# A four-layer gated residual kernel: the group normalisation moves from ScalarE to VectorE

### Which function is being tuned?

```python
def _gn(v, G=32, eps=1e-5):                  # per sample and group of 32 channels
    g = v.reshape(B_, H_, W_, G, C_ // G)
    m = mean(g, axis=(1, 2, 4)); s = var(g, axis=(1, 2, 4))
    return ((g - m) / sqrt(s + eps)).reshape(v.shape)

def conv(coeffs, W, b, threshold):
    gate = sigmoid(einsum('bcnd,ed->bcne', coeffs, W) + b)
    gated = coeffs * gate
    return where(abs(gated) < threshold, 0.0, gated)

x = x + conv(_gn(x), W, b, threshold)        # four times
```

### Which lines change?

The four normalising operations of each chunk, one per sample, are issued by VectorE as a multiply and an add with a scale and a shift per partition. In the main loop they stand between gating and statistics. ScalarE keeps its other work in the same order. VectorE's program gets the waits that ScalarE's had and one for the high part of the chunk whose buffer is overwritten.

```diff
--- before.py
+++ after.py
@@ -247,18 +247,6 @@
                 act.wait_ge(gated_ready, i + 1)
                 nc.scalar.activation(banks[:, i % tiles, :], gated[:, i % 2, :], ACT.Abs).then_inc(magnitudes, 1)
 
-            def normalise(j):
-                b = batch_of[j]
-                act.wait_ge(spread, b + 1)
-                if j >= NORM_RING:
-                    act.wait_ge(gated_ready, j - NORM_RING + 1)
-                for s in range(SAMPLES):
-                    col = j % tiles * SAMPLES + s
-                    last = nc.scalar.activation(
-                        of_sample(normed[:, j % NORM_RING, :], s), of_sample(xs[:, j % X_RING, :], s), ACT.Identity,
-                        scale=coef[:, b % 2, 0, col:col + 1], bias=coef[:, b % 2, 1, col:col + 1])
-                last.then_inc(normed_ready, 1)
-
             def high_part(j):
                 act.wait_ge(normed_ready, j + 1)
                 if j >= N_RING:
@@ -269,22 +257,17 @@
             sum_piece(0)
             sum_piece(1)
             for k in range(0, tiles, 2):
-                normalise(k)
                 high_part(k)
                 if k + 2 < tiles:
                     sum_piece(k + 2)
-                normalise(k + 1)
                 high_part(k + 1)
                 if k + 2 < tiles:
                     sum_piece(k + 3)
             for j in range(tiles, NORM_LEAD):
-                normalise(j)
                 high_part(j)
             act.wait_ge(params, 32)
             for i in range(total):
                 gate(i)
-                if i + NORM_LEAD < total:
-                    normalise(i + NORM_LEAD)
                 magnitude(i)
                 if i + NORM_LEAD < total:
                     high_part(i + NORM_LEAD)
@@ -334,6 +317,20 @@
                 nc.vector.transpose(coef[:, b % 2, :, :],
                                     coef_turned[:, b % 2, :].unsqueeze(2).to_broadcast([P, 2, TURN]))\
                     .then_inc(spread, 1)
+
+            def normalise(j):
+                b = batch_of[j]
+                dve.wait_ge(spread, b + 1)
+                if j >= NORM_RING:
+                    dve.wait_ge(gated_ready, j - NORM_RING + 1)
+
+                    dve.wait_ge(hi_ready, j - NORM_RING + 1)
+                for s in range(SAMPLES):
+                    col = j % tiles * SAMPLES + s
+                    last = nc.vector.tensor_scalar(
+                        of_sample(normed[:, j % NORM_RING, :], s), of_sample(xs[:, j % X_RING, :], s),
+                        coef[:, b % 2, 0, col:col + 1], coef[:, b % 2, 1, col:col + 1], ALU.mult, ALU.add)
+                last.then_inc(normed_ready, 1)
 
             def low_part(j):
                 dve.wait_ge(hi_ready, j + 1)
@@ -383,6 +380,8 @@
                 scale_piece(k)
                 scale_piece(k + 1)
                 spread_coef(k // 2)
+                normalise(k)
+                normalise(k + 1)
                 for q in (k, k + 1):
                     low_piece(q)
                 for q in (k, k + 1):
@@ -404,6 +405,7 @@
             aggregate(tiles // 2)
             spread_coef(tiles // 2)
             for j in range(tiles, NORM_LEAD):
+                normalise(j)
                 low_part(j)
             for j in range(2 * tiles, STAT_LEAD):
                 statistics(j)
@@ -412,6 +414,8 @@
                 if j < total and j % tiles == 0:
                     spread_coef(batch_of[j])
                 gating(i)
+                if j < total:
+                    normalise(j)
                 if c < total:
                     statistics(c)
                     if c % tiles == tiles - 1:
```

### What does the profiler show before the change?

How to read it: one execution, slowest core, us unless ns; L and a number is a source line. 1 busy time by engine, 2 the same in 40 slices (tenths; PEclk the granted TensorE clock), 3 DMA queues, 4 the chain that set the end, 5 groups by cost and what they waited for, 6 DMA issues and landing times.

```text
span 2778.1 us, 34887 instructions
## 1 busy us (share of the span) xinstructions
PE 2663.9 (96%) x12288; PEld 1203.8 (43%) x12288; DVE 1528.9 (55%) x2932; ACT 1770.2 (64%) x3650; POOL 941.7 (34%) x749
## 2 busy tenths in 40 slices
PE   0589999999999999999999999999999999999998
PEld 0234444444444444444444444444444444444444
DVE  1365556655555655555555555556555555555542
ACT  1286666666666666666666666666666666666663
POOL 0143333333333333333333333333333333333332
PEclk9799999999999999999999999999999999999999
DMA  4133333333333333333333333333333333333311
GB/s 124 35 125 112 103 100 127 119 111 100 106 99 112 118 108 115 108 113 106 105 106 107 113 110 104 108 119 123 100 102 103 99 107 99 103 102 99 107 61 53
DMA packets 161743, 289.64 MB, mean 104 GB/s; under 512 B 22304, under 2 KB 26400, under 8 KB 161568
## 3 DMA queue, kind: packets, MB, share of 16 engines
q1 hardware_dynamic: 161568, 287.42, 32.1%
HBM read 153.11 MB, written 134.23 MB: 103 GB/s over the span
## 4 chain that ended last, share of the span: by engine, by line
PE 94%; DMA 3%; ACT 1%; issue 1%; SPq 0%; DVE 0%; POOL 0%; POOLq 0%
PE banks L203 94%; DMA w_sums<-w_sum 3%; DMA w_all<-w_sums 1%; ACT normed L257 1%; SPq L149 0%; ACT n_hi L266 0%; POOL w_hi L452 0%; ACT banks L242 0%; SPq L159 0%; DVE stats L316 0%; ACT banks L248 0%; ACT w_hi L234 0%; DVE n_lo L340 0%; DVE gated L307 0%; SPq L168 0%
## 5 line engine op out<-in xcount | busy, mean ns | idle before, releaser
L203 PE MATMUL banks<-n_hi,w_hi 128*128 128x512 f16 x4096 | 1556.8, 380 | 106.8 <-DVE n_lo L340 83.4
L203 PE MATMUL banks<-n_lo,w_hi 128*128 128x512 f16 x4096 | 1556.4, 380 | 0.0
L203 PE MATMUL banks<-n_hi,w_lo 128*128 128x512 f16 x4096 | 1556.2, 380 | 0.0
L446 POOL TENSOR_TENSOR xs<-xs,gated 128x512 f32<-128x512 f32 x512 | 837.3, 1635 | 1704.8 <-DVE gated L307 1704.8
L242 ACT ACTIVATE banks<-banks,bias,z_scale 128x512 f32<-128x512 f32 x512 | 384.6, 751 | 886.3 <-PE banks L203 886.2
L257 ACT ACTIVATE normed<-xs,coef 128x128 f32<-128x128 f32 x2048 | 855.1, 494 | 102.6 <-DVE coef L334 102.6
L301 DVE TENSOR_TENSOR gated<-normed,banks 128x512 f32<-128x512 f32 x512 | 351.9, 687 | 805.2 <-ACT banks L242 805.2
L203 PEld LDWEIGHTS banks<-n_hi,w_hi 128*128 128x128 f16 x4096 | 401.4, 98 | 596.4 <-DVE n_lo L340 87.5
L203 PEld LDWEIGHTS banks<-n_hi,w_lo 128*128 128x128 f16 x4096 | 401.7, 98 | 486.1 <-issue 5.0
L203 PEld LDWEIGHTS banks<-n_lo,w_hi 128*128 128x128 f16 x4096 | 401.5, 98 | 484.0 <-issue 3.0
L307 DVE SCALAR_TENSOR_TENSOR gated<-banks,threshold,gated 128x512 f32<-128x512 f32 x512 | 380.2, 743 | 326.2 <-ACT banks L248 326.2
(11 more groups left out here) (26 smaller groups left out, 110.5 us busy)
## 6 DMA issues: line engine op xcount, KB each, us to landing
out_t<-xs SPq DMA_DIRECT2D x512, 256.0 KB, 2.0
xs<-out_t SPq DMA_DIRECT2D x384, 256.0 KB, 2.9
xs<-x_t SPq DMA_DIRECT2D x128, 256.0 KB, 3.0
landing<-w_t SPq DMA_DIRECT2D x24, 512.0 KB, 3.9
w_hi<-w_t SPq DMA_DIRECT2D x4, 512.0 KB, 7.5
w_lo<-w_t SPq DMA_DIRECT2D x4, 512.0 KB, 8.4
w_all<-w_sums SPq DMA_DIRECT2D x32, 64.0 KB, 5.3
w_sums<-w_sum SPq DMA_DIRECT2D x32, 0.5 KB, 8.2
```

The source lines that it names most:

```text
L203: last = nc.tensor.matmul(banks[:, e, :], w[:, half, e, k * P:(k + 1) * P], n[:, j, :], start=(k == 0 and w is w_hi and n is n_hi), stop=( ...
L446: nc.gpsimd.tensor_tensor(xs[:, i % X_RING, :], xs[:, i % X_RING, :], gated[:, i % 2, :], ALU.add).then_inc(summed, 1)
```

### How fast was the old version?

| | before |
|---|---|
| median of 3 runs | 2786.48 us (2784.75 to 2787.28) |
| profiled execution, own time | 2779.91 us |
| span of the profiled execution | 2778.1 us |
| TensorE (PE) busy | 2663.9 us (96%) |
| ScalarE (ACT) busy | 1770.2 us (64%) |
| VectorE (DVE) busy | 1528.9 us (55%) |
| GpSimd (POOL) busy | 941.7 us (34%) |
| normalising on ScalarE, 2048 operations | 855.1 us |
| mean granted TensorE clock | 0.992 of full speed |

### Faster or slower?

Change in run time: +0.18%.

| | before | after |
|---|---|---|
| median of 16 runs each | 2785.91 us (2783.72 to 2787.69) | 2791.14 us (2788.12 to 2792.47) |
| ratio | | 1.0018, 95% interval 1.001 to 1.0025 |
| span of the profiled execution | 2778.1 us | 2786.2 us |
| TensorE (PE) busy | 2663.9 us | 2663.9 us |
| ScalarE (ACT) busy | 1770.2 us | 1049.5 us |

The kernel became slower by 5.2 us, a ratio of 1.0018. TensorE's busy time is the same to the tenth, so the loss lies in time in which TensorE stood still.

The account below looks back on a forecast made before the run. The prediction took TensorE to bound the steady part, with nothing gained or lost there. At the start, -2.7 us from weight preparation and +2.0 from the catch-up gave about -0.7 us: 2785.8 us, between 2780.5 and 2791.

Parts of the forecast that it names:

- a gain of 2.7 us: Weight preparation at the start: three chained normalisations at 0.8 us on VectorE, not 1.69 on ScalarE, save about 0.9 each.
- a loss of 2.0: Catch-up after the weight preparation: VectorE becomes the limit at about 3.6 us per chunk; some six chunks cost 0.33 more each.
- The steady part is free: Steady part: VectorE rises to 3.8 of 5.18 us per chunk, TensorE should not notice; no gain, no cost.
- The slow-side rival: Strided short operations take 0.5 us each, VectorE exceeds TensorE's 5.18 us per chunk: about 2830 us; slower by over 0.2%: 0.13.

### Why was the prediction wrong?

The forecast was no measurable change: 2785.8 us, from a gain of 2.7 us and a loss of 2.0. The kernel became 5.2 us slower, to 2791.14 us, just above the forecast's range of 2780.5 to 2791. That this is still within 0.2% of the kernel before, to which the forecast gave 0.75, is no merit of its sum: both terms are small beside 2786 us, and both were wrong.

The main cause is the catch-up that follows the weight preparation: there the tiles that TensorE finished early are gated at the pace of the fullest engine, and TensorE waits for the last chunk that is normalised in it. The change made VectorE that engine, and the stretch from the first gating to the point from which TensorE has no more gaps grew from 19.0 to 24.0 us. With the six chunks of that stretch alone back on ScalarE the kernel took 2782.08 us against 2782.21 of the kernel before on the same chip; with the ten chunks ahead of it back and these six left on VectorE it took 2787.58.

**The steady part is free: right.** TensorE was forecast not to notice that VectorE goes from 3.0 to 3.8 of 5.18 us per chunk. It is at 763 us per 193 chunks, 3.95 us, and TensorE has no gap from 180 to 2700 us. The slow-side rival, that the short operations would push VectorE above TensorE's 5.18 us for all of the run, did not come about: four of them take 1.02 us there, not 2.

**The catch-up gets longer because VectorE becomes its limit: the mechanism was right, the size was 5.0 us, not 2.0.** The prediction took 2.8 + 0.8 = 3.6 us per chunk on VectorE against 3.27 on ScalarE, an excess of 0.33, six times. By the starts of the gatings in the two traces, the six chunks took 0.92, 0.63, 0.61, 1.39, 0.82 and 0.62 us more each, the last counted to TensorE's start. What lay in that was:

- The excess that was forecast, 1.3 us. VectorE's chunk without any hold-up by GpSimd is 3.53 us, 0.26 above the 3.27 that ScalarE had set, and this applies to five chunks. That 3.53 is so near to the forecast's 3.6 is luck in part: the four normalising operations take 1.03 us, not 0.8, and VectorE's other work 2.50, not 2.8.
- GpSimd's hold-up, which the forecast did not have, about 1.8 us. In the catch-up the chunks follow so closely that GpSimd's 1.64 us addition of the last chunk still runs when the normalisation starts; the four operations then take 1.39 us instead of 1.03, in five of the six chunks. With the additions of the first six chunks cut to 64 of 512 columns it is 1.03 us each time, the stretch 22.2 us instead of 24.0, and the time 2785.23 us, against the 2787.58 of the run above that has the same catch-up with whole additions. The Trainium skill, "SBUF — State Buffer", section "SBUF: two separate sides", says that a GpSimd operation and a VectorE operation in a two-port mode or with two SBUF inputs exclude each other on a shared port pair: the one that starts first holds it for its whole instruction, and the other waits. The traces agree in who waits, but an overlap of 0.5 to 0.6 us cost 0.36; in which mode VectorE ran the normalisation no run here shows.
- Work that had been hidden behind the other engine, about 1.9 us. Once per eight chunks VectorE gathers the statistics (a transposition and an aggregation); with ScalarE as the limit this fell into VectorE's idle time, and now it adds about 0.95 us to the fourth chunk (4.85 us, from its gating at 157.79 us to the next at 162.64, against 3.90). In the first chunk ScalarE's normalisation had run while VectorE took statistics (142.52 us on, against 141.25 to 143.88), and this chunk was only 2.6 us long; now it is 3.5. This point and the first make up what is left of the 5.0 us, by the traces; they were not removed one by one.

**Three normalisations on the chain save 0.9 us each: wrong, they save nothing.** The forecast put 0.8 us on VectorE against 1.69 on ScalarE for those that the profile's chain passes at 41.70, 80.06 and 135.95 us of the kernel before.

- The first saves nothing: it took 1.88 us on VectorE. GpSimd was splitting a weight (42.16 to 43.28 us) when it started at 42.26; with GpSimd idle, at 139.01 us, the same four operations took 1.13. The next round, at 69.81 us before and 72.01 after, went the same way. The two lost 0.38 us between the start of the normalisation and the next transfer.
- The second was not on the path, though the chain leads through it: the piece of weights whose sums left next, at 83.07 us, had been summed at 76.5 us, before this normalisation began, and the transfer waited for the one ahead of it.
- The third, with that of the next chunk, is the only gain: 0.39 us (from the transposition that spreads the scales and shifts to the first gating 8.21 us before, 7.82 after), as large as the loss.

By the times of the runs, the preparation on either engine is the same: 2782.08 us with it on VectorE and 2782.14 with it on ScalarE, with the catch-up on ScalarE in both. That it ended 2.7 us later in the profiled execution is mostly the length of small transfers of weight sums, which is 7 to 15 us each and varies from one execution to the next: the changed kernel and the run with the additions cut to 64 columns are the same up to the first gating, and have it at 146.55 and 144.89 us.

The step that failed is thus the sum "-2.7 + 2.0", in both terms. The gain was counted with 0.8 us against 1.69 in three places, of which one was not on the path and another met GpSimd at work. The loss was counted with one excess of 0.33 us for every chunk: it left out the hold-up by GpSimd, the gathering of statistics and the short first chunk. By the runs and traces the terms were about 0.0 and +5.0.

### What carries over to other kernels?

Work that moves between two engines costs nothing where a third engine sets the pace, as in the steady part here; read its price in the stretch where the pace is set by the two engines between which it moves, here 19 us out of 2780. When the limit there changes over, count everything in the new engine's order, also what had been hidden in its idle time, and ask what runs beside it when the chunks follow each other without pauses: a duration from the steady part does not hold there. A saving in a chain of rounds is to be counted only for the rounds in which the next transfer really waits for it.

### What did the hardware show?

VectorE and GpSimd slowed each other while they worked on different data, and the operation that started later paid, with less than the whole overlap. VectorE's four normalising operations took 1.03 us alone, 1.39 when GpSimd's addition of 512 columns had still 0.5 us to run, and 1.88 when GpSimd's 1.12 us weight split had begun 0.1 us earlier.

The opposite case is there too. In the kernel before, VectorE's low part of a weight started at 41.59 us and the GpSimd split at 41.61, and the split took 2.16 us; in the kernel after, the split came before the low part and took 1.12:

```profile
41.61 2.16 POOL L452 TENSOR_SCALAR w_hi<-w_lo,w_scale 128x1024 f16<-128x1024 f32 x1 [9.78 <-DVE w_scale L357]
```

```profile
42.16 1.12 POOL L456 TENSOR_SCALAR w_hi<-w_lo,w_scale 128x1024 f16<-128x1024 f32 x1 [10.55 <-DVE w_scale L354]
```

In the two rounds where this happened, the splits got shorter by 2.1 us together, while the two normalisations took 1.7 us more than 1.03 each. GpSimd's addition itself pays in nearly every chunk: it starts some 0.2 us after VectorE's low part and takes 1.64 us, but 1.26 in the last ten chunks of either kernel, which have no low part beside it. Not every VectorE operation takes part: in the kernel before, the gating at 149.67 us and the statistics at 150.27 ran during an addition (149.23 to 150.89) and took 0.68 and 0.75 us, as they do without one.

A 128-element operation with a scale and a shift per partition takes 0.26 us from start to start on VectorE (1.02 us for four) and 0.39 on ScalarE (1.56 us for four, from 1502.34 to 1503.90 us of the kernel before). A statistics operation of VectorE on twice as many elements takes 0.33 us from start to start (0.66 for two). The short operation is thus dearer per element; whether by a part that does not go with its length or by its step of two elements, no run here shows.
